# The result of a two-expert layer added up in DRAM by GpSimd's adding transfers instead of by VectorE

## The edit

`xs`, which is final for the attention before the second experts begin, is stored to the result as soon as it is complete, in four transfers of 1 MB. The end no longer passes through SBUF. GpSimd issues, for eight chunks of 512 tokens, a transfer of 512 KB from the first choices in `y_dram` that adds to the result in DRAM, and then eight more for the second choices, each after the first addition of its chunk has landed. For these transfers to be contiguous, `y_dram` now holds all first choices and then all second choices; the routing computes the scatter's rows accordingly, and the loads of y in the first layer read it in that order.

```diff
+ROWS = 8
+CHUNKS = 8
...
-        y_v = [d.rearrange("(p i k) h -> p i k h", p=P, k=TOPK) for d in y_dram]
+        y_v = y_dram[0].rearrange("(k p i) h -> p k i h", p=P, k=TOPK)
+        out_c = out.rearrange("b (c p r) h -> c p (b r h)", c=CHUNKS, r=ROWS)
+        y_c = y_dram[1].rearrange("(k c p r) h -> k c p (r h)", k=TOPK, c=CHUNKS, r=ROWS)
...
@@ SyncE, first layer
-                sp.dma_start(ybuf[:, b], pair(y_v[0], b)).then_inc(L[0].y_loaded[b], 16)
+                sp.dma_start(ybuf[:, b], y_v[:, :, 2 * b:2 * b + 2]).then_inc(L[0].y_loaded[b], 16)
...
@@ SyncE, end
-            wait_scattered(1)
-            for j in range(4):
-                sp.dma_start(ybuf[:, j], pair(y_v[1], j)).then_inc(L[1].y_loaded[j], 16)
-
-            def finish(g, j, more):
-                sp.wait_ge(L[1].y_used, g + 1)
-                if more:
-                    sp.dma_start(ybuf[:, j], pair(y_v[1], g + 4)).then_inc(L[1].y_loaded[j], 16)
-                sp.dma_start(pair(out_v, g), pair(xs, g)).then_inc(out_stored, 16)
...
-            sp.wait_ge(out_stored, 16 * NG)
+            sp.wait_ge(x_done, NG)
+            for c in range(4):
+                sp.dma_start(out_v[:, 8 * c:8 * c + 8, :], xs[:, 8 * c:8 * c + 8, :]).then_inc(x_stored, 16)
+            sp.wait_ge(out_stored, 16 * CHUNKS)
...
@@ GpSimd, experts: after the first gathers
+                pool.wait_ge(l.placed, 1)
...
@@ GpSimd, after the second experts
+            pool.wait_ge(x_stored, 64)
+            for k in range(RING):
+                pool.wait_ge(L[1].scattered[k], 16 * sum(halves(s) for s in range(k, NP, RING)))
+            for c in range(CHUNKS):
+                pool.dma_start(out_c[c], y_c[0, c], accum_op=ALU.add, max_dma_last_dim=ROWS * H * 4).then_inc(first_added[c], 16)
+            for c in range(CHUNKS):
+                pool.wait_ge(first_added[c], 16)
+                pool.dma_start(out_c[c], y_c[1, c], accum_op=ALU.add, max_dma_last_dim=ROWS * H * 4).then_inc(out_stored, 16)
...
@@ VectorE, routing
-                v.scalar_tensor_tensor(out=sidx[:, :], in0=nam[:, 1, :], scalar=-1.0, in1=nam[:, 0, :],
-                                       op0=ALU.add, op1=ALU.add)
-                st.done(v.tensor_scalar(gidx[:, :], nam[:, 1, :], -1.0, 0.0, ALU.add, ALU.max))
-                st.done(v.tensor_single_scalar(gidx[:, :], gidx[:, :], 1, ALU.logical_shift_right))
+                st.done(v.tensor_scalar(parity[:, :], nam[:, 1, :], -1.0, 0.0, ALU.add, ALU.max))
+                st.done(v.tensor_single_scalar(gidx[:, :], parity[:, :], 1, ALU.logical_shift_right))
                 dve.wait_ge(l.names, 1)
                 v.engine_nop().then_inc(l.routed, 1)
-                st.done(v.tensor_single_scalar(parity[:, :], sidx[:, :], 1, ALU.bitwise_and))
+                v.tensor_copy(nam[:, 1, :], gidx[:, :])
+                st.done(v.tensor_single_scalar(parity[:, :], parity[:, :], 1, ALU.bitwise_and))
                 st.done(v.tensor_copy(second[:, :], parity[:, :]))
+                st.done(v.scalar_tensor_tensor(out=nam[:, 1, :], in0=second[:, :], scalar=float(T), in1=nam[:, 1, :],
+                                               op0=ALU.mult, op1=ALU.add))
+                v.tensor_tensor(sidx[:, :], nam[:, 1, :], nam[:, 0, :], ALU.add).then_inc(l.placed, 1)
...
@@ VectorE, first layer's sum
-                    return v.tensor_tensor(pair(xs, g), pair(xs, g), ybuf[:, j, :, c, :], ALU.add)
+                    return v.tensor_tensor(pair(xs, g), pair(xs, g), ybuf[:, j, c], ALU.add)
...
@@ VectorE, end
-            def last_body(it):
-                for j in range(4):
-                    combine(l1, it * 4 + j, j, it)
-            st.loop(NG // 4, 4, last_body)
```

More of the change, by code:

```diff
@@ L220, in build @@
                    "p (u c t) -> p u c t", u=2, c=KC) for t in xn1]]
-        ybuf = area(0, 4, 2, TOPK, H)
+        ybuf = area(0, 4, TOPK, 2, H)
         xn_a = area(2048, 4, 2, H)
@@ L282, in __init__ @@
                 self.name_col, self.names_T, self.names = s("name_col"), s("names_T"), s("names")
-                self.hot_used, self.routed = s("hot_used"), s("routed")
+                self.hot_used, self.routed, self.placed = s("hot_used"), s("routed"), s("placed")
                 self.ones_in = s("ones_in")
@@ L289, in __init__ @@
                 self.y_ps, self.y_sb = s("y_ps"), s("y_sb")
-                self.y_loaded = [s(f"y_loaded_{j}") for j in range(4 if n else 2)]
+                self.y_loaded = [s(f"y_loaded_{j}") for j in range(0 if n else 2)]
                 self.y_used = s("y_used")
@@ L301, in build @@
         q_T, q_hi, q_lo, o_ps, x_done = sem("q_T"), sem("q_hi"), sem("q_lo"), sem("o_ps"), sem("x_done")
-        out_stored = sem("out_stored")
+        x_stored, out_stored = sem("x_stored"), sem("out_stored")
+        first_added = [sem(f"first_added_{c}") for c in range(CHUNKS)]
         block = ctx.enter_context(nc.Block())
@@ L362, in _ @@
             stages(sp, store_xn)
[L364 to L370, removed]
+            for k in range(RING):
+                sp.wait_ge(L[0].scattered[k], 16 * sum(halves(s) for s in range(k, NP, RING)))
             for b in range(2):
-                sp.dma_start(ybuf[:, b], pair(y_v[0], b)).then_inc(L[0].y_loaded[b], 16)
+                sp.dma_start(ybuf[:, b], y_v[:, :, 2 * b:2 * b + 2]).then_inc(L[0].y_loaded[b], 16)
             sp.dma_start(wv, Wv.rearrange("(c p) o -> p c o", p=P)).then_inc(out_w_loaded, 16)
@@ L379, in _ @@
                     sp.wait_ge(L[0].y_used, g + 1)
-                    sp.dma_start(ybuf[:, b], pair(y_v[0], g + 2)).then_inc(L[0].y_loaded[b], 16)
+                    sp.dma_start(ybuf[:, b], y_v[:, :, bass.ds(g * 2 + 4, 2)]).then_inc(L[0].y_loaded[b], 16)
             for b in range(2):
@@ L392, in _ @@
                     sp.dma_start(qin[:, j], pair(q_dram, g + 4)).then_inc(q_loaded[j], 16)
-            wait_scattered(1)
-            for j in range(4):
-                sp.dma_start(ybuf[:, j], pair(y_v[1], j)).then_inc(L[1].y_loaded[j], 16)
-            def finish(g, j, more):
-                sp.wait_ge(L[1].y_used, g + 1)
-                if more:
-                    sp.dma_start(ybuf[:, j], pair(y_v[1], g + 4)).then_inc(L[1].y_loaded[j], 16)
-                sp.dma_start(pair(out_v, g), pair(xs, g)).then_inc(out_stored, 16)
-            with sp.Fori(0, NG // 4 - 1) as it:
-                for j in range(4):
-                    finish(it * 4 + j, j, True)
-            for j in range(4):
-                finish(NG - 4 + j, j, False)
-            sp.wait_ge(out_stored, 16 * NG)
+            sp.wait_ge(x_done, NG)
+            for c in range(4):
+                sp.dma_start(out_v[:, 8 * c:8 * c + 8, :], xs[:, 8 * c:8 * c + 8, :]).then_inc(x_stored, 16)
+            sp.wait_ge(out_stored, 16 * CHUNKS)
         @block.gpsimd
```

## What the kernel has to compute

```python
T, H, E, K = 4096, 256, 8, 2
top_vals, top_idx = jax.lax.top_k(x @ router_weight, K)
scores = jax.nn.softmax(top_vals, axis=-1)
w = zeros((T, E)).at[arange(T)[:, None], top_idx].set(scores)
...                                   # the experts: down[t, e]
ffn = jnp.einsum('te,teh->th', w, down)

x = x + 0.5 * ffn(layernorm(x))
x = x + attn(layernorm(x))
x = x + 0.5 * ffn(layernorm(x))       # the change acts on this sum
return x
```

## Where the time went without the edit

| what | value |
|---|---|
| time, median of 3 runs | 868.97 us (868.59 to 870.82) |
| the profiled execution's own time | 871.75 us |
| span of its trace | 869.8 us |
| busy: TensorE, VectorE, ScalarE, GpSimd | 73%, 57%, 37%, 49% |
| DMA, whole span | 87.58 MB, mean 101 GB/s |
| HBM read, written | 53.58 MB, 35.39 MB |
| y loads at both layers | 32 x 512 KB, median 4.0 us to land |
| stores of the result | 16 x 256 KB, median 5.9 us to land |

### One profiled run, no edit

One profiled execution on the slowest core, in us unless ns is written; L12 is line 12 of the kernel. 1 busy time (PEld: TensorE's weight loads), 2 busy tenths in 40 slices (PEclk: granted clock), 3 DMA queues, 4 the chain that ended last, 5 costly groups with the idle time before them and its releaser, 6 DMA issues.

```text
span 869.8 us, 13643 instructions
## 1 busy us (share of the span) xinstructions
PE 633.0 (73%) x3724; PEld 523.2 (60%) x3725; DVE 492.7 (57%) x1187; ACT 323.2 (37%) x728; POOL 422.3 (49%) x484
## 2 busy tenths in 40 slices
PE   2563368988889798278878699536889887888910
PEld 2563247866667687256656499525778676776710
DVE  6776834534444444379996288683444444453536
ACT  2454223433333344244555144222334333343400
POOL 3556054665556563348788300005456565566320
PEclk9999978989999999789999699757899999999965
DMA  9563021222222231334331243202122222223169
GB/s 321 184 211 98 1 84 56 77 73 78 70 73 87 74 84 49 110 98 129 113 109 39 95 137 118 61 7 78 61 72 70 78 83 72 78 73 90 46 218 373
DMA packets 51591, 87.58 MB, mean 101 GB/s; under 512 B 15587, under 2 KB 31001, under 8 KB 51044
## 3 DMA queue, kind: packets, MB, share of 16 engines
q1 hardware_dynamic: 20898, 43.30, 15.0%
q0 software_dynamic: 13664, 35.42, 13.2%
q10 hardware_dynamic: 16994, 8.44, 3.2%
HBM read 53.58 MB, written 35.39 MB: 102 GB/s over the span
## 4 chain that ended last, share of the span: by engine, by line
PE 46%; DVE 19%; issue 9%; DMA 7%; another core or an unknown queue 7%; POOL 6%; ACT 4%; SPq 1%; ACTq 1%; DVEq 0%; POOLq 0%
PE ps L783 12%; PE ps L781 10%; PE ps L782 10%; PE ps L772 8%; DMA work<-y_dram 3%; DVE xs L1284 2%; PE ps L776 2%; DVE work L1087 2%; DVE work L1309 2%; PE ps L799 2%; DVE bst L1071 1%; DVE work L1258 1%; POOL up_lo L440 1%; DVE work L1308 1%
## 5 line engine op out<-in xcount | busy, mean ns | idle before, releaser
L772 PE MATMUL ps<-cst,work 128*128 128x128 f32 x824 | 138.8, 295 | 125.0 <-DVE work L1087 55.1
L480 POOL DMA_INDIRECT y_dram<-work,sidx x142 | 143.2, 1008 | 170.6 <-ACT work L645 134.5
L772 PEld LDWEIGHTS ps<-cst,work 128*128 128x128 f32 x824 | 102.1, 151 | 151.2 <-DVE work L1258 63.9
L472 POOL DMA_INDIRECT work<-xn_dram,gidx x142 | 141.0, 993 | 45.8 <-issue 44.5
L781 PE MATMUL ps<-up_hi,xT_hi 128*128 x284 | 130.5, 459 | 1.6 <-issue 1.6
L783 PE MATMUL ps<-up_hi,xT_lo 128*128 x284 | 119.3, 420 | 1.8 <-issue 1.8
L782 PE MATMUL ps<-up_lo,xT_hi 128*128 x284 | 118.4, 417 | 0.7 <-issue 0.7
L1246 DVE TENSOR_SCALAR work<-ps 128x256 f32<-128x256 f32 x142 | 59.4, 419 | 95.7 <-issue 56.5
L636 ACT ACTIVATE work<-ps 128x256 f32<-128x256 f32 x142 | 55.1, 388 | 128.5 <-PE ps L783 93.8
L645 ACT ACTIVATE work<-ps,slot_gate 128x256 f32<-128x256 f32 x142 | 59.7, 472 | 104.3 <-PE ps L783 62.6
L1228 DVE SCALAR_TENSOR_TENSOR slot_gate<-work,sign,second 128x1 f32<-128x1 f32 x142 | 26.1, 223 | 121.5 <-ACT xT_hi L622 114.2
(11 more groups left out here) (152 smaller groups left out, 1454.4 us busy)
## 6 DMA issues: line engine op xcount, KB each, us to landing
work<-y_dram SPq DMA_DIRECT2D x32, 512.0 KB, 4.0
xs<-L_attn_x SPq DMA_DIRECT2D x4, 1024.0 KB, 7.8
work<-L_ffn_gate_up_proj SPq DMA_DIRECT2D x8, 512.0 KB
q_dram<-work ACTq DMA_DIRECT2D x16, 256.0 KB, 2.7
work<-q_dram SPq DMA_DIRECT2D x16, 256.0 KB, 2.8
out<-xs SPq DMA_DIRECT2D x16, 256.0 KB, 5.9
xn_dram<-work SPq DMA_DIRECT2D x16, 255.0 KB, 4.0
xn_dram<-work ACTq DMA_DIRECT2D x16, 255.0 KB, 2.2
```

Of the source, the lines that this page charges most:

```text
L472: pool.indirect_dma_start(xg[:, k, u, 1:H + 1], None, xn_dram[n], bass.IndirectOffsetOnAxis(ap=gidx[:, 2 * s + u:2 * s + u + 1], axis=0)). ...
L480: pool.indirect_dma_start(y_dram[n], bass.IndirectOffsetOnAxis(ap=sidx[:, 2 * s + u:2 * s + u + 1], axis=0), ysb[:, k, u, :], None, bounds ...
L772: ins = nc.tensor.transpose(ps[:, bank, k:k + P], src[:, u, c * P:(c + 1) * P], ident)
```

## Forecast, written ahead of the run

The prediction took the kernel after the last expert slot to be bound by transfers alone: last scatter landed at 834.3, plus 3 for issue and landing, 41.5 for additions and 1 for the end, gave 880 us, range 864 to 906.

## Measured

Run time went up by 1.7%.

| | kernel before | changed kernel |
|---|---|---|
| median of 10 runs | 869.45 us (865.04 to 879.04) | 884.42 us (879.64 to 889.94) |
| ratio, 95% interval | | 1.0174 (1.0141 to 1.0208) |
| the profiled execution | 871.75 us, span 869.8 | 883.07 us, span 881.2 |

The change makes the kernel slower by 12 to 18 us; the two profiled executions stand 11.3 us apart. Single executions of either kernel spread over 10 to 14 us, so stages are compared within traces, and the total by the interval.

The account below looks back on a forecast made before the run.

Parts of the forecast that it names:

- an addition counts as two reads: In the end after the last scatter, adding 8.4 MB of y reads 16.8 MB at 392 to 413 GB/s, about 41.5 us.
- the writes do not add to it: In the end, the two reads are the limit, about 41.5 us; the 8.4 MB written take no further time.
- The rival in which reads and writes both count: In the end, 25 MB count against the DMA engines, some 62 us, kernel about 900 us; no chance of its own given.
- second choices wait for first ones: In the end, eight chunks of first choices keep the engines fed while second choices wait, so that order costs little.
- The rival on the faster side: In the end, additions run at a copy's rate: 8.4 MB in about 21 us, kernel about 859 us; chance of faster 0.22.
- start and end cost 3 us and 1 us: Around the end's bytes: issue and first landing about 3 us (1 us GpSimd, 2.09 us scatter), the end about 1 us.
- the early store of x costs at most 1 us: At the second experts' start, 4.2 MB, some 10 us, fits in 560 to 580 us with at most 1 us lost.
- the routing's extra operations hide behind the first gathers: In the routing, the extra vector operations are hidden behind the first gathers; no separate size given.

## Looking back

### Why the prediction was right, and where a term was off

**The main cause.** The kernel is slower because a transfer that adds moves y at 211 GB/s, half the rate of a copy into SBUF and two thirds of the rate of a copy within DRAM. In the changed kernel the end moves 8.4 MB of y at that rate, 39.7 us from first to last bytes. The old end moved 12.6 MB, y in and the result out, in 33.9 us, at 392 GB/s over most of it. A third fewer bytes are counted and they take 6 us longer. Four runs separate the addition from everything around it:

| transfers of y by GpSimd | into the result in DRAM | into x in SBUF |
|---|---|---|
| adding | 211 GB/s | 211 GB/s |
| copying | 326 GB/s | 430 GB/s |

Adding runs at the same rate in both columns, so it is not DRAM's bandwidth that sets it. With pieces of 4 KB instead of 8 KB it was 211 GB/s once more, so it is not the number of pieces. GpSimd's queue copies at 430 GB/s, so it is not the queue. With the old end put back and the rest of the change kept, the end was 35.9 us long again, and ten runs showed no difference to the kernel before.

**Expected: an addition counts as two reads.** The prediction took 16.8 MB of reads at about 404 GB/s, 41.5 us; measured were 39.7, or 211 GB/s of y, which doubled is 422, close to the 430 of the copies into SBUF. That the cost is a factor of two against a copy into SBUF is shown. That the second read is what takes the time, rather than the adding itself going at half the engines' pace, is not: both give the same figures in every run here. So the size of this step is borne out, and its reason stays argued. The Trainium skill, in "DMA: Bandwidth & Descriptors", section "Rules for kernel authors", says that an accumulating transfer reads its destination and writes it later, for destinations in HBM or SBUF alike. The equal rates into DRAM and into SBUF agree with it; no run here shows the read itself.

**Expected: the writes do not add to it.** The rival in which reads and writes both count had 62 us for the end's bytes and 900 us for the kernel. It fell: 39.7 us. That second choices wait for first ones cost nothing visible either, as expected: the DMA share was 1.03 from 840 to 876 us. The rival on the faster side, additions at the rate of a copy, 859 us, fell by the same measurement. And even plain copies in DRAM, which leave the sum out, needed 26.2 us, not the 21 us which that rival took from the old end's rate.

**Expected: start and end cost 3 us and 1 us.** Here a term was mis-sized. The start took 2.3 us. The end took 3.6 us from the last bytes to the end of the span, against 0.7 before; the forecast's 1 us is near the old figure, and the new end is another one. The errors, 1.8 us less for the bytes, 0.7 us less for the start and 2.6 us more for the end, cancel: the forecast had 45.5 us from the last scatter's landing to the end, and the trace has 45.6. That they meet so closely is luck. So of the 10 us by which the end grew, 6 are the longer stretch of bytes, and 4 are that GpSimd's transfers start 1.3 us later and finish 2.9 us later than SyncE's loads and stores did.

**Expected: the early store of x costs at most 1 us, in a stretch where the DMA engines are nearly idle.** The place was wrong and the size nearly right. The forecast read a share of 0.10 from 560 to 580 us; the store ran from about 547 us until nearly 560, beside the last stores of the normalised tokens, and the very last of these took 9.41 us to land, where 2.2 was the median before. VectorE had twelve operations of routing to do meanwhile and waited only 0.84 us. In a second execution of the changed kernel, and in those with copies in place of additions and with pieces of 4 KB, it waited 1.35 to 1.40 us; with the old end put back it was 0.84 again, and in the two runs without the early store there was no such wait.

**Expected: the routing's extra operations hide behind the first gathers.** They did: VectorE had written the rows for the scatters by 583.7 us, and the first scatter was issued at 608.7. With the old end put back and the rest of the change kept, the time was 1.0008 of the kernel before (0.9969 to 1.0046), so the early store, the new order of y's rows and the longer routing together cost nothing that these runs can tell, and 4 us at most.

**The total.** The forecast was 880 us, added up from the one trace before, with the last scatter landing where it did there; the measured median is 884.42. The medians differ by 15 us, with an interval of 12 to 18. The two traces are 11.4 us apart. In them the changed kernel is 2.6 us ahead when VectorE normalises the last tokens (548.9 against 551.5 us), loses 1.4 us from there to the first gather and 2.7 us from the first gather to the last scatter, and 10 us in the end. Only the 10 us, and of the 1.4 the wait for the early store, are tied to the change; the 2.7 stand in one trace of each kernel, and the ten runs with the old end, which keep the routing and the order of y's rows, do not bear them out as a cost. So the 2 to 8 us by which the medians' difference exceeds the end's 10 stay open.

### What to carry to other kernels

Before a vector engine's additions are handed to adding transfers, ask whether the DMA engines are already the limit: here they were at a share of 1.01 while VectorE was off the path, so the change moved work onto the one resource that was full. Count an adding transfer as twice its bytes against loads into SBUF (211 against 430 GB/s here), whether its destination lies in DRAM or in SBUF. By that count it pays only where the transfers have slack, or where it saves more than its own size in other traffic, which no run here tried: in this kernel it took 4.2 MB of stores out of the end and put 8.4 MB of second operands in.

### What the runs showed of the hardware

- Copies from DRAM to DRAM ran at 326 GB/s, while the same queue copied from DRAM into SBUF at 430. What holds the first back was not tried. The Trainium skill, in "DMA: Bandwidth & Descriptors", section "Bandwidth", has 425 GB/s for a 16 MB load from HBM to SBUF issued from GpSimd; the 430 of these transfers of 1 MB, several in flight, agrees with it.
- A kernel that ends with GpSimd's transfers into DRAM shows 3.2 to 3.6 us between the last bytes and the end of the span (four runs, copies among them). One that ends with SyncE's stores shows 0.7 to 1.1 us (four kernels). Whether the queue or the kind of transfer makes this was not separated.
- The HBM read counter of the page stayed at 53.58 MB with 8.4 MB of additions in DRAM, and it has the same figure with copies in their place: the read of the destination is not in it, and by its bytes alone such a transfer looks as cheap as a copy.
